# Layer 3's listed experts with a row buffer of eight experts in place of three

## The chip, the cores and the metric

The kernel is one program on one core of a Trainium2 chip. The time is that of the whole program in microseconds (us), the median of several executions. One further execution was recorded by the hardware profiler; its rows are the ones shown here. The engines are TensorE (PE; PEld is its loading of stationary operands), VectorE (DVE), ScalarE (ACT), GpSimd (POOL) and SyncE (SP). Times in rows are us from the first instruction of the profiled execution.

## The reference, cut to what matters

Eight blocks follow each other (four layers, each with an attention or scan block and a feed-forward block), each closed by a residual and a layernorm over tokens of width 128. There are 4096 tokens. The change touches only the last feed-forward block, an expert-choice mixture: each of 8 experts picks the 512 tokens that score best for it, and adds its weighted result to their rows.

```
Sm = jax.nn.softmax(xf @ Wr + br, axis=-1)          # xf: 4096 x 128, E = 8
G_t, idx_t = jax.lax.top_k(Sm.T, k)                 # k = 4096 / 8 = 512
tokens = xf[idx]                                    # gather, 512 rows for each expert
mid = silu(einsum('keh,ehf->kef', tokens, Wu) + bu) # 128 -> 341
out = einsum('kef,efh->keh', mid, W_down) + b_down  # 341 -> 128
y = zeros_like(xf).at[idx].add(G[..., None] * out)  # a token may be picked by several experts
```

## The kernel before

The whole kernel is written as a row of blocks. Within a block every engine has its own hand-written list of instructions, and they meet by counting semaphores; a block ends when all engines have come to its end. The function `listed_experts` is the block of this change. It begins when `token_lists` has put the 4096 token numbers (512 for each expert, as 4 columns of 128) into the tile `listed`. Two tensors lie in DRAM: `x_rows` (name in the profile: l_rows), 4096 rows of 128 values and the 8 weights of the token, 544 bytes each, and `y_sum` (l_sum), 4096 rows of 128, which already holds the residual.

For each expert `e` the work is this chain:

- POOL, `gather(e)`, line 3051: four indirect DMAs, each of which fetches 128 rows into `xs[:, e % RING, j]`. They raise the semaphore `x_in[e % RING]`. From expert RING on, the first of them waits until the expert that used this place of the buffer has been scaled (`scaled`).
- PE, `turn(e)`, line 3077: four transposes of the fetched rows; ACT copies them to `xT` (line 3118).
- PE, `rise(e)`, line 3086: three matmul groups of 512 columns (shown as 6 matmuls), each followed by the Silu of ACT into `hid` (line 3126).
- PE, `fall(e)`, line 3095: 12 products back to width 128 (shown as 24 matmuls). Its result tile `res` has two places, so `fall(e)` waits for the scaling of expert e-2.
- DVE, line 3139: four multiplications by the token weight, which is column D + e of the fetched row, into `ys[:, e % 2]`. `ys` has two places, so from expert 2 on DVE waits until the scatters of expert e-2 have landed (`added`).
- POOL, `scatter(e)`, line 3059: four indirect DMAs that add 128 rows each to `y_sum`. The first of them waits for `scaled` of its own expert and, from expert 1 on, for `added` of all scatters of the experts ahead of it. That second wait is needed because two experts may add to the same row.

PE runs `turn(0)` and then `rise(e)`, `turn(e+1)`, `fall(e)` for each expert. The order on POOL follows from RING, which is 3:

```
for e in range(RING - 1):
    gather(e)
for e in range(E):
    if e + RING - 1 < E:
        gather(e + RING - 1)
    scatter(e)
```

SP waits for all 32 scatters (line 3147) and then loads `y_sum` back into `x_tok` in eight DMAs (line 3148). The layernorm `n7ln` (lines 107 to 143) and the store of the output follow; nothing in them belongs to the change.

Of the kernel before, what the change touches and what calls it, by code (L numbers as in the profile page):

```python
# [17 lines left out]
D = 128  # L18
# [3003 lines left out]
def listed_experts(nc, keep, tag, listed, x_rows, y_sum, weights_in, loads, x_out, rows, up, b_up, down, arrived):  # L3022

    E, RING, ROW = 8, 3, D + 8
    nf, per = len(rows), TG
    RAW = 4
    with ExitStack() as st:
# [121 lines left out]
def layer3_ffn(nc, keep, a):  # L3151
# [6 lines left out]
    with ExitStack() as st:  # L3158
        c = Core(nc, st, "l3f")
        up = c.sb("up", [P, pairs, F])  # L3160
        b_up = c.sb("b_up", [P, pairs, 3])
        down = c.sb("down", [P, pairs, 3, 2, D])
        logits, probs, hot = c.sb("logits", [P, NT * 8]), c.sb("probs", [P, NT * 8]), c.sb("hot", [P, NT * 8])
        listed = c.sb("listed", [P, NT], mybir.dt.int32)
        weights_in, x_out, weights_out = c.sem("weights_in"), c.sem("x_out"), c.sem("weights_out")
        tiles = lambda x: x.rearrange("(t p) d -> p t d", p=P)
        x3 = keep.x_tok[:].rearrange("p (t d) -> p t d", d=D)
        wd = a["L3_ffn_W_down"]
        loads = [(up[:], a["L3_ffn_W_up"].rearrange("g h f -> h g f")),
                 (b_up[:].rearrange("p g k -> p (g k)"), a["L3_ffn_b_up_cols"])]  # L3170
        for f, r in enumerate(rows):
            for g in range(pairs):
                loads.append((down[0:r, g, f], wd[2 * g:2 * g + 2, f * P:f * P + r, :].rearrange("e p h -> p e h")))

        for g in range(pairs):
            loads.append((down[rows[2]:rows[2] + 1, g, 2],
                          a["L3_ffn_b_down"][2 * g:2 * g + 2].rearrange("(o e) h -> o e h", o=1)))
        stores = [(tiles(x_rows[:, 0:D]), x3, x_out), (tiles(y_sum), x3, x_out)]
        router(nc, keep, "l3f", logits, a["L3_ffn_Wr"], a["L3_ffn_br_col"], loads + stores, weights_in)
        softmax8(nc, keep, "l3f", logits, probs)  # L3180
        top_tokens(nc, keep, "l3f", probs, hot, N // E)
        token_lists(nc, keep, "l3f", probs, hot, listed, list_dram, tiles(x_rows[:, D:D + E]), weights_out)
        heights = [P, P, rows[2] + 1]
        listed_experts(nc, keep, "l3f", listed, x_rows, y_sum, weights_in, len(loads), x_out, rows,
                       lambda e, f: up[:, e // 2, f * P:f * P + rows[f]], lambda e, f: b_up[0:rows[f], e // 2, f:f + 1],
                       lambda e, f: down[0:heights[f], e // 2, f, e % 2], keep.arrived)
# [94 lines left out]
```

## Time and profile before

| what | us |
|---|---|
| median of 3 runs | 2784.01 |
| lowest and highest of the 3 runs | 2779.9 and 2786.52 |
| the profiled execution, its own time | 2779.26 |
| its span, first to last instruction | 2777.5 |
| first gather of the block starts | 2636.99 |
| last scatter of the block starts | 2743.54 |
| first load of the sum by SP starts | 2746.82 |

The block with the gathers and scatters is the last 5% of the program. A row of the timeline gives the start, the duration, the engine, the source line, and the output and input of the instruction; in brackets stands how long its engine sat idle ahead of it and what ended that. The word issue there means that no other engine or transfer was waited for. The duration of a DMA on POOL is the time POOL works on issuing it, and the transfer itself lands later.

### The profile page before, as it was taken

The page shows a single profiled execution, that of the slowest core. Times are in us where ns is not written, and L with a number is a line of the kernel's source. Part 1 is how long each engine was busy: PE and PEld are TensorE (multiplying, and loading weights), DVE is VectorE, ACT ScalarE, POOL GpSimd, SP SyncE. Part 2 cuts the span into 40 slices and gives each one's busy share as a digit, 9 for nine tenths or more (in the row PEclk, how much of TensorE's full clock was granted, in tenths as well). Part 3 has the DMA queues.
Part 4 walks back from the last instruction along what each step waited for, and adds up shares of the span by engine and source line. Part 5 has one row for each costly group of instructions (what it writes and reads, how often), then busy time and mean ns, then how long its engine had stood idle before and what let it go on. Part 6 is the DMA issues. An engine that isn't in the chain of part 4 may idle for free. (4 is left out here: it accounts for less than half of the span.)

```text
span 2777.5 us, 62401 instructions
## 1 busy us (share of the span) xinstructions
PE 2213.6 (80%) x20701; PEld 1255.2 (45%) x20702; DVE 1798.2 (65%) x3493; ACT 1351.0 (49%) x2490; POOL 569.7 (21%) x876
## 2 busy tenths in 40 slices
PE   5999999999967996669767689999994898453362
PEld 2333333333345775346545455555552565332242
DVE  7999999999963335279823967777775333584602
ACT  4688888888832333632322357777772232201021
POOL 2222222222200000026300012222222202130073
PEclk8899999999988998859988999999996999775576
DMA  4111111111111000000050010000004111003034
GB/s 145 32 34 34 33 34 34 33 34 33 34 44 31 0 0 0 7 1 0 0 193 31 1 25 19 19 19 19 15 16 141 34 38 39 18 0 91 3 44 80
DMA packets 101768, 97.61 MB, mean 35 GB/s; under 512 B 15568, under 2 KB 76476, under 8 KB 101436
## 3 DMA queue, kind: packets, MB, share of 16 engines
q1 hardware_dynamic: 94012, 88.13, 11.0%
q0 software_dynamic: 7680, 8.53, 1.8%
q8 instruction: 40, 0.66, 0.1%
q14 instruction: 36, 0.29, 0.0%
HBM read 63.71 MB, written 24.53 MB: 32 GB/s over the span
## 5 line engine op out<-in xcount | busy, mean ns | idle before, releaser
L930 DVE TENSOR_REDUCE l0h_negmax<-l0h_s 128x1 f32<-128x1024 f32 x528 | 633.3, 1221 | 43.1 <-PE l0h_s L847 16.1
L917 ACT ACTIVATE l0h_pT<-l0h_s 128x512 f32<-128x512 f32 x1024 | 555.7, 595 | 153.2 <-PE l0h_s L855 153.1
L2202 DVE TENSOR_REDUCE l2a_negmax<-l2a_sc 128x1 f32<-128x1024 f32 x256 | 309.8, 1215 | 135.0 <-PE l2a_sc L2104 135.0
L2182 ACT ACTIVATE l2a_pT<-l2a_sc,l2a_negmax 128x1024 f32<-128x1024 f32 x256 | 285.4, 1115 | 112.1 <-DVE l2a_negmax L2202 112.1
L855 PE MATMUL l0h_s<-l0h_qs,l0h_ks 112*32 112x512 bf16 x4096 | 336.4, 389 | 0.0
L866 PE MATMUL l0h_mix<-l0h_pT,l0h_vs 128*32 128x256 f32 x4096 | 311.5, 380 | 0.0
L2104 PE MATMUL l2a_sc<-l2a_qT,l2a_kT 64*128 64x512 f32 x512 | 254.4, 615 | 1.8 <-issue 1.8
L2104 PE MATMUL l2a_sc<-l2a_qT,l2a_kX 64*128 64x512 f32 x512 | 252.6, 615 | 0.0
L847 PE MATMUL l0h_s<-l0h_ks,l0h_qs 32*128 32x512 bf16 x1056 | 208.9, 393 | 15.7 <-PEq L840 8.5
L816 POOL TENSOR_TENSOR l0h_qs<-l0h_diag,l0h_mcut 16x1024 bf16<-16x1024 bf16 x65 | 138.4, 2128 | 293.2 <-DVE l0h_mcut L940 293.2
L855 PEld LDWEIGHTS l0h_s<-l0h_qs,l0h_ks 112*32 112x32 bf16 x4096 | 99.7, 93 | 180.2 <-ACT l0h_pT L917 106.1
L2068 POOL TENSOR_TENSOR l2a_vs<-l2a_xv,l2a_share 128x128 f32<-128x128 f32 x256 | 102.1, 399 | 357.6 <-DVE l2a_share L2215 357.6
L436 DVE SCALAR_TENSOR_TENSOR x_tok<-l0fex_res,l0f_comb,x_tok 128x128 f32 x256 | 72.0, 344 | 156.9 <-PE l0fex_res L385 156.9
L847 PEld LDWEIGHTS l0h_s<-l0h_ks,l0h_qs 32*128 32x128 bf16 x1056 | 49.8, 91 | 234.4 <-issue 218.3
L414 ACT ACTIVATE l0fex_hid<-l0fex_raw 128x512 f32<-128x512 f32 x128 | 76.4, 597 | 147.6 <-PE l0fex_raw L374 147.6
L2116 PEld LDWEIGHTS l2a_out<-l2a_pT,l2a_vs 128*32 128x32 f32 x4096 | 104.0, 110 | 97.3 <-issue 69.7
L2116 PE MATMUL l2a_out<-l2a_pT,l2a_vs 128*32 128x128 f32 x4096 | 138.6, 276 | 1.0 <-POOL l2a_vs L2068 1.0
L385 PEld LDWEIGHTS l0fex_res<-l0f_w,l0fex_hid 128*128 128x128 f32 x1024 | 123.1, 192 | 26.8 <-issue 26.8
L866 PEld LDWEIGHTS l0h_mix<-l0h_pT,l0h_vs 128*32 128x32 f32 x4096 | 124.6, 110 | 23.2 <-issue 0.7
L374 PE MATMUL l0fex_raw<-x_T,l0f_w 128*128 x256 | 121.1, 601 | 14.7 <-PEq L361 14.7
L385 PE MATMUL l0fex_res<-l0f_w,l0fex_hid 128*128 128x128 f32 x1024 | 123.4, 275 | 0.0
L2104 PEld LDWEIGHTS l2a_sc<-l2a_qT,l2a_kX 64*128 64x128 f32 x512 | 85.5, 186 | 60.3 <-issue 36.2
(669 smaller groups left out, 3500.2 us busy)
## 6 DMA issues: line engine op xcount, KB each, us to landing
l0h_qs<-l_query_parts SPq DMA_DIRECT2D x402, 32.0 KB
l2a_kX<-l2a_kT SPq DMA_DIRECT2D x64, 128.0 KB
l0h_ks<-l_key_parts SPq DMA_DIRECT2D x268, 16.0 KB
l0h_ks<-l_key_parts SPq DMA_DIRECT2D x134, 32.0 KB
l1f_w<-in_L_ffn_e_W SPq DMA_DIRECT2D x1, 4096.0 KB
l1f_wg<-in_L_ffn_e_Wg SPq DMA_DIRECT2D x1, 4096.0 KB
l_query_parts<-l0p_parts SPq DMA_DIRECT2D x8, 384.0 KB, 3.4
l_key_parts<-l0p_parts SPq DMA_DIRECT2D x8, 384.0 KB, 4.0
```

The lines of the kernel that those rows point to most:

```text
L374: ins = nc.tensor.matmul(raw[0:rows[f], place], up(u, f), x, start=True, stop=True)
L385: ins = nc.tensor.matmul(result(u % 2, j), hid[0:w.shape[0], u % 2, f, j * P:(j + 1) * P], w, start=(f == 0), stop=(f == nf - 1))
L816: nc.gpsimd.tensor_tensor(qs[M:FULL, r].rearrange("p (t q) -> p t q", q=P), diag[M:FULL], mcut[M:FULL].unsqueeze(1).to_broadcast([FULL - M ...
L847: ins = nc.tensor.matmul(s1[:, t % 2, o * GW:(o + 1) * GW], qs[group, r, t * P:(t + 1) * P], ks[group, r, o * GW:(o + 1) * GW], start=True ...
L855: ins = nc.tensor.matmul(s2[k * V1:(k + 1) * V1, o], ks[0:FULL, r, t * P + k * V1:t * P + (k + 1) * V1], qs[0:FULL, r, o * GW:(o + 1) * GW ...
L866: ins = nc.tensor.matmul(mix[k * V1:(k + 1) * V1, q, 0:QB], vs[:, q, t], pT[:, t % TR, k * QB:(k + 1) * QB], start=(t == 0), stop=(t == QT ...
L917: nc.scalar.activation(pT[:, t % TR, o * GW:(o + 1) * GW], s2[:, o], ACT.Exp, scale=INV).then_inc(exp_done, 1)
L930: nc.vector.tensor_reduce(negmax[:, q, 0, t:t + 1], s1[:, t % 2], AX.X, ALU.max, negate=True).then_inc(max_done, 1)
L2104: ins = nc.tensor.matmul(sc[:, slot, half * GW:(half + 1) * GW], keys, qT[rows, r], start=True, stop=True)
L2116: ins = nc.tensor.matmul(out[g * VP:(g + 1) * VP, half * P:(half + 1) * P], vs[:, i, j], pT[:, i, j * P:(j + 1) * P], start=(kt == 0 and h ...
L2182: nc.scalar.activation(pT[:, kt % RING], sc[:, slot], ACT.Exp, bias=negmax[:, slot:slot + 1], accum_out=total[:, kt % RING:kt % RING + 1]) ...
L2202: nc.vector.tensor_reduce(negmax[:, slot:slot + 1], sc[:, slot], AX.X, ALU.max, negate=True).then_inc(max_done, 1)
```

## The change

One number is changed: the number of experts for which `xs` has room, from 3 to 8.

```diff
@@ listed_experts
-    E, RING, ROW = 8, 3, D + 8
+    E, RING, ROW = 8, 8, D + 8
```

`xs` grows from 3 x 4 x 136 to 8 x 4 x 136 values of 4 bytes on each partition, that is from 6,528 to 17,408 bytes. There is one semaphore `x_in` for each place of the buffer, so eight in place of three. PE reads `xs[:, e % RING]` and waits for `x_in[e % RING]`, DVE reads the weights from the same place; what they execute stays the same in number and order, and so do ACT and SP. No gather waits for `scaled` any more.

On POOL the order changes, since the loops above run to RING - 1 ahead of the first scatter. The list of POOL's instructions in this block, as a difference (l3fle_xs is `xs`, l_rows is `x_rows`, l_sum is `y_sum`, l3fle_ys is `ys`, xN is how many follow each other):

```order
 L3045 UNCONDITIONAL_BRANCH
-L3051 DMA l3fle_xs<-l_rows,l3f_listed 128x136 x12
-L3059 DMA l_sum<-l3fle_ys,l3f_listed 4096x128 x4
-L3051 DMA l3fle_xs<-l_rows,l3f_listed 128x136 x4
...
-L3059 DMA l_sum<-l3fle_ys,l3f_listed 4096x128 x12
+L3051 DMA l3fle_xs<-l_rows,l3f_listed 128x136 x32
+L3059 DMA l_sum<-l3fle_ys,l3f_listed 4096x128 x32
 L3043 UNCONDITIONAL_BRANCH
```

The five groups of four gathers that stood between the scatters of experts 0 to 5 now stand ahead of the first scatter. The last twelve scatters (experts 5, 6 and 7) had no gather between them before either.

The same place with the waits, for POOL in the kernel before. The names in the brackets are those that the semaphores' numbers had in an earlier block: l0p_v_done is `scaled` here and l0h_s1_ready is `added`.

```order
L3059 DMA l_sum<-l3fle_ys,l3f_listed 4096x128 [waits l0p_v_done]
L3059 DMA l_sum<-l3fle_ys,l3f_listed 4096x128 x3
L3051 DMA l3fle_xs<-l_rows,l3f_listed 128x136 [waits l0p_v_done]
L3051 DMA l3fle_xs<-l_rows,l3f_listed 128x136 x3
L3059 DMA l_sum<-l3fle_ys,l3f_listed 4096x128 [waits l0h_s1_ready,l0p_v_done]
```

And in the changed kernel, POOL again, from the second gather on; here l0h_pv_done is `scaled` and l0h_v_ready is `added`:

```order
L3051 DMA l3fle_xs<-l_rows,l3f_listed 128x136 x31
L3059 DMA l_sum<-l3fle_ys,l3f_listed 4096x128 [waits l0h_pv_done]
L3059 DMA l_sum<-l3fle_ys,l3f_listed 4096x128 x3
L3059 DMA l_sum<-l3fle_ys,l3f_listed 4096x128 [waits l0h_v_ready,l0h_pv_done]
L3059 DMA l_sum<-l3fle_ys,l3f_listed 4096x128 x3
```

The wait for the scatters ahead was there before; what moved is what stands between those scatters and this wait.

## Rows read from the trace of the kernel before

**Rows 1.** POOL timeline, from the block's first gather to the first scatter.

```profile
2636.99 0.99 POOL L3051 DMA_INDIRECT l3fle_xs<-l_rows,l3f_listed  x1 [32.73 <-POOLq L2925]
2638.28 0.97 POOL L3051 DMA_INDIRECT l3fle_xs<-l_rows,l3f_listed  x1 [0.30 <-issue]
2639.55 0.94 POOL L3051 DMA_INDIRECT l3fle_xs<-l_rows,l3f_listed  x1 [0.30 <-issue]
...
2649.54 0.94 POOL L3051 DMA_INDIRECT l3fle_xs<-l_rows,l3f_listed  x1 [0.30 <-issue]
2650.79 0.94 POOL L3051 DMA_INDIRECT l3fle_xs<-l_rows,l3f_listed  x1 [0.30 <-issue]
2655.43 1.64 POOL L3059 DMA_INDIRECT l_sum<-l3fle_ys,l3f_listed  x1 [3.70 <-DVE l3fle_ys L3139]
```

**Rows 2.** POOL timeline, the last scatter of expert 5, then experts 6 and 7.

```profile
2724.26 1.55 POOL L3059 DMA_INDIRECT l_sum<-l3fle_ys,l3f_listed  x1 [0.30 <-issue]
2728.36 1.55 POOL L3059 DMA_INDIRECT l_sum<-l3fle_ys,l3f_listed  x1 [2.55 <-DMA l_sum<-l3fle_ys,l3f_listed]
...
2733.93 1.55 POOL L3059 DMA_INDIRECT l_sum<-l3fle_ys,l3f_listed  x1 [0.30 <-issue]
2737.97 1.55 POOL L3059 DMA_INDIRECT l_sum<-l3fle_ys,l3f_listed  x1 [2.50 <-DMA l_sum<-l3fle_ys,l3f_listed]
...
2743.54 1.55 POOL L3059 DMA_INDIRECT l_sum<-l3fle_ys,l3f_listed  x1 [0.30 <-issue]
```

**Rows 3.** Who waited for whom in the block: us in total, times, longest.

```profile
PE l3fle_turned L3077 <- DMA l3fle_xs<-l_rows,l3f_listed: 37.2, 6, 12.6
POOL l_sum L3059 <- DMA l_sum<-l3fle_ys,l3f_listed: 5.0, 2, 2.5
```

**Rows 4.** POOL timeline, one turn of gathers and scatters between others.

```profile
2663.01 1.01 POOL L3051 DMA_INDIRECT l3fle_xs<-l_rows,l3f_listed  x1 [0.30 <-issue]
...
2668.10 1.61 POOL L3059 DMA_INDIRECT l_sum<-l3fle_ys,l3f_listed  x1 [0.30 <-issue]
...
2675.61 1.01 POOL L3051 DMA_INDIRECT l3fle_xs<-l_rows,l3f_listed  x1 [0.30 <-issue]
```

**Rows 5.** SP timeline, after the scatters.

```profile
2746.82 5.51 SPq L3148 DMA_DIRECT2D x_tok<-l_sum  x8
```

**Rows 6.** Line 3059, the scatters, from issue to landing.

```profile
DMA to landing us min/median/max: 3.2/3.4/4.9
```

**Rows 7.** DVE timeline, the scaling of experts 0 and 1.

```profile
2654.03 1.13 DVE L3139 TENSOR_SCALAR l3fle_ys<-l3fle_res,l3fle_xs 128x128 f32<-128x128 f32 x4 [16.53 <-PE l3fle_res L3095]
2660.32 1.13 DVE L3139 TENSOR_SCALAR l3fle_ys<-l3fle_res,l3fle_xs 128x128 f32<-128x128 f32 x4 [5.17 <-PE l3fle_res L3095]
```

**Rows 8.** Line 3059, only the last scatter of expert 1.

```profile
L3059 POOL DMA_INDIRECT l_sum<-l3fle_ys,l3f_listed x1: 1551/1551/1551, 2673.7 to 2673.7; - x1
DMA to landing us min/median/max: 3.3/3.3/3.3
```

**Rows 9.** Line 3051, the gathers, from issue to landing.

```profile
DMA to landing us min/median/max: 2.5/2.6/2.8
```

**Rows 10.** Busy us by engine in three stretches, then PEclk, DMA share, GB/s.

```profile
2640.00:2652.00 12.00, 7.38 (x22) 3.88 (x23) 0.00 (x0) 3.11 (x5) 8.99 (x10) 0.60 0.25 56
2696.00:2700.00 4.00, 4.00 (x20) 4.00 (x20) 0.00 (x0) 0.37 (x1) 3.39 (x3) 0.50 0.42 36
2728.00:2746.00 18.00, 3.04 (x25) 2.75 (x24) 1.13 (x4) 0.68 (x1) 12.40 (x8) 0.69 0.32 27
```

**Rows 11.** PE timeline: expert 0's turn and rise, then one fall at either clock.

```profile
2643.53 1.08 PE L3077 MATMUL l3fle_turned<-ident,l3fle_xs 128*128 128x128 f32 x4 [12.62 <-DMA l3fle_xs<-l_rows,l3f_listed]
2645.37 4.91 PE L3086 MATMUL l3fle_raw<-l3fle_xT,l3f_up 128*128 128x512 f32 x6 [0.76 <-ACT l3fle_xT L3118]
...
2657.34 2.94 PE L3095 MATMUL l3fle_res<-l3f_down,l3fle_hid 128*128 128x128 f32 x24 [0.34 <-ACT l3fle_hid L3126]
...
2695.54 5.33 PE L3095 MATMUL l3fle_res<-l3f_down,l3fle_hid 128*128 128x128 f32 x24
```

## What the change should do to the time

> **What bounds the kernel now.** The chain that ended last is found too late in the program to help here: it covers only the layernorm at the end. So I read the timeline of POOL first, from the block's first gather to its last scatter. After its first gather POOL is idle for more than 0.3 us at only three places. Ahead of the first scatter it waits 3.70 us for DVE's scaling [rows 1]. Ahead of the scatters of experts 6 and 7 it waits 2.55 and 2.50 us for the landing of the scatters just issued [rows 2, 3]. Everywhere else it goes from one issue to the next with 0.30 us between them [rows 1, 4]. SP's load of the sum starts at 2746.82 [rows 5], which is 3.28 us after the start of the last scatter [rows 2] and so about when that lands [rows 6], and all of the layernorm hangs on it. The block is therefore bound by POOL's issuing, plus those three waits. PE is not the bound: it was through with its turn, rise and fall for experts 0 and 1 in time, and its six waits for gathered rows, 37.2 us, but for the first are waits for gathers that POOL had not yet issued [rows 3].
>
> The durations: a gather takes 0.94 us and its pitch in a row is 2650.79 - 2649.54 = 1.25 us [rows 1]. A scatter takes 1.55 us, pitch 1.86 us, since (2743.54 - 2737.97) / 3 = 1.86 [rows 2]. The sum for 32 of each is 40.0 + 59.5 us, and both orders contain it.
>
> **The change, part by part.**
>
> *What goes (a): the wait ahead of the first scatter.* POOL now issues gathers 13 to 32 where it stood idle. The 32nd ends near 2637.0 + 32 x 1.25 = 2677.0, and expert 0 has been scaled since 2655.2 and expert 1 since 2661.5 [rows 7]. What is saved is 3.70 - 0.30 = 3.40 us.
>
> *What goes (b): the changing between the two kinds.* The first gather after a scatter takes 1.01 us in place of 0.94, and the group of four, up to the first scatter, takes 2668.10 - 2663.01 = 5.09 us [rows 4] against 4 x 1.25 = 4.99. The first scatter after a gather takes 1.61 us in place of 1.55, and the group takes 2675.61 - 2668.10 = 7.51 us [rows 4] against 4 x 1.86 = 7.42. There are five gather groups inside the scatters, and six scatter groups behind gathers, of which one stays. That is 5 x 0.10 + 5 x 0.09 = 0.95, say 1.0 us saved. Its bounds are 0 and 1.2.
>
> *What comes (c): the wait for landing, at five more places.* This is the large term. `scatter(e)` waits until all scatters ahead of it have landed. For experts 1 to 5 this wait was paid in full by the four gathers in between: 5.09 us of issuing [rows 4] lie behind the last scatter, which lands 3.3 us after its start, thus 1.8 us after its end [rows 6, 8]. With the gathers gone from there nothing is left to issue, and POOL stands still, as it does already ahead of experts 6 and 7. The distance from the last scatter of one expert to the first of the next is 2728.36 - 2724.26 = 4.10 us and 2737.97 - 2733.93 = 4.04 us [rows 2], against 1.86 us for neighbours in one group. The price is 2.18 to 2.24 us for each place, and 5 places give 10.9 to 11.2 us, say 11.0.
>
> Could the price be another where experts 1 to 5 stand? The landing time is what decides it. The last scatter of expert 1, with gathers issued right behind it, took 3.3 us [rows 8]; the median of all 32 is 3.4 us and one alone took 4.9 us [rows 6]. So the presence of gathers makes no difference that shows, and I take the price of experts 6 and 7. As far bounds I take a landing as fast as a gather's, 2.5 us [rows 9], which is rival A below, and one as slow as the single 4.9, which would add 5 x 1.5 = 7.5 us; one case in 32 doesn't make it likely, and at one place of five it is 1.5 us.
>
> *The Trainium skill against the row.* Scatters land 3.2 to 3.4 us after the start of their issue, but for one [rows 6]. The Trainium skill, in "DMA: Bandwidth & Descriptors", section "Anatomy of one DMA — SWDGE (gpsimd) path", gives a DMA of GpSimd about 2.0 us fixed and its bytes at 436 GB/s, which is an estimate of 2.15 us for 64 KB. With it in place of 3.35 the five waits would cost 6.0 us less by the page, and the sum would be about +0.6 us. The row is of this very transfer, so the row stands.
>
> *The other engines.* PE, ACT, DVE and SP execute the same lists. PE now gets its rows sooner: the gathers of expert e have landed at about 2637 + 5.0 (e + 1) + 1.7, the last at 2678.7. It runs ahead until expert 4, whose fall must wait for the scaling of expert 2; that needs the place in `ys` of expert 0, whose scatters start at 2677.0 and have landed 5.58 + 3.35 us later, at 2686. From there DVE scales expert e when the scatters of expert e-2 have landed. Its scatter starts only when those of e-1 have landed too, one period of 5.57 + 4.04 = 9.61 us later [rows 2], so 1.13 us of scaling [rows 7] are covered with more than 8 us to spare. If that cover were gone, each of six experts would cost 1.13 us plus a handover.
>
> The larger `xs` (10,880 bytes more) and five more semaphores add no instruction. I cost them at nothing.
>
> **The sum.** 11.0 - 3.4 - 1.0 = +6.6 us. Counted as a timeline it is the same: first scatter at 2677.0; first of expert 1 at 2677.0 + 5.7 + 4.1 = 2686.8; first of expert 7 six periods of 9.61 later, at 2744.5; last scatter 5.57 us on, at 2750.1, against 2743.54 [rows 2], which is +6.6. All behind it is shifted by that. The profiled execution took 2779.26 us and would take 2785.9. It lies 4.75 us under the median of the three runs, 2784.01, and just under the lowest of them. Put on the median, the forecast is **2790.6 us**, slower by 0.24%. 0.2% is 5.6 us, about what a measurement of this kernel can tell from no change. The three runs lie 6.6 us apart, so the sum stands only 1 us above that line, and the same mechanism may well be measured as no change.
>
> **The rivals.**
>
> *A, not slower: scatters alone in the queue land sooner.* The place is the wait ahead of the scatters of experts 1 to 5. If a landing took 2.5 us as the quickest gathers do [rows 9], the distance would be 2.5 + 0.7 = 3.2 us, the price 5 x 1.36 = 6.8 us, and the sum +2.4: **2786.4 us**, within 0.2%. The gain of (a) and (b) wins from a landing under 2.0 us. Against it: experts 6 and 7 had the queue to themselves and waited 2.5 us all the same [rows 2], with the transfers busy at a share of 0.32 [rows 10], and no scatter in the trace was quicker than 3.2 us [rows 6].
>
> With the figure of the Trainium skill weighed above, "DMA: Bandwidth & Descriptors", the same mechanism would give 2784.6 us.
>
> *B, much slower: a long row of gathers backs up.* The kernel before never issues more than 12 in a row. If from the 13th on each had to wait for the landing of the one ahead, the pitch would be 2.6 [rows 9] in place of 1.25, and 20 gathers would cost 27 us: **2817.6 us**. For it speaks only that the trace doesn't show it. Against it: pitch and duration of the 11th and 12th are those of the third [rows 1], a gather has landed before the second or third behind it is out, and the transfers' share in that stretch is 0.25 [rows 10].
>
> *C, slower: PE becomes late.* PE waits more, so its granted clock may stay at the 1.2 GHz level. It was 0.50 of full speed, that level, during the fall that began at 2695.54 [rows 10], and there a turn, a rise and a fall take 1.08 + 4.91 + 5.33 = 11.3 us [rows 11], more than the period of 9.61. But PE is ahead when the scatters start: from the fall of expert 4 at 2687.4 to the start of expert 7's scatter at 2744.5 it has three more experts to do, 5.3 + 3 x 11.3 = 39.2 us of work in 57 us. It decides only from 17 us for an expert. If it did so by 5 us, the time would be **2795.6 us**.
>
> That the change doesn't do what it says is excluded by the order of POOL's instructions: 32 gathers, then 32 scatters.
>
> **How the numbers follow.** The mechanism of the sum has a chance of 0.87. Of that I give 0.51 to a measured slowing of over 0.2% and 0.36 to one within it, because of the spread of the runs and the margin of 1 us. A has 0.08, nearly all within 0.2%; B has 0.03 and C 0.02, both slower. Together: slower 0.56, same 0.42, faster 0.02. For the range I take the terms' own bounds (+5.9 to +7.8: waits of 10.9 to 11.2 us, changing of 0 to 1.2 us) and about 3 us on either side for the median of a few runs, some more at the lower side, as the profiled execution lies lower and A at 2786.4 is to be inside: **2785.0 to 2796.5 us**. A and C are inside; B is outside, and the rest of what is left out is the spread of the runs and slower landings as the one of 4.9 us.
>
> **What would show it.** In POOL's timeline of the changed kernel: 32 gathers at 1.25 us, the last starting near 2675.8; the first scatter at once behind it, with an idle time of 0.3 us and no wait for DVE. The row for POOL's wait on the landing of scatters should hold 7 waits and 17.6 us in place of 2 and 5.0 [rows 3], the last scatter start at 2750.1 and SP's load at 2753.4. DVE's scaling should wait for the landing of scatters six times. A shorter idle time than 2.5 us ahead of the scatters of experts 1 to 5 would speak for A, a pitch above 1.25 from the 13th gather on for B, a wait of POOL for the scaling for C. The prediction is wrong if the distance between the groups isn't 4.1 us, or if something behind SP's load changes its length.

## The result, and the profile after

| | before | after |
|---|---|---|
| median of 8 runs each, us | 2784.69 | 2791.88 |
| lowest and highest | 2779.9 and 2787.52 | 2788.22 and 2794.98 |
| profiled execution, its own time | 2779.26 | 2793.66 |
| its span | 2777.5 | 2791.9 |
| first gather starts | 2636.99 | 2644.72 |
| first load of the sum by SP starts | 2746.82 | 2761.30 |
| from the one to the other | **109.83** | **116.58** |

The ratio is 1.0027, with a 95% interval from 1.0016 to 1.0038: slower, by 7.2 us in the medians. The forecast was 2790.6 us, slower by 6.6. The interval alone would allow anything from 4.5 to 10.6 us.

The two profiled executions lie 14.4 us apart, twice as far as the medians. The table says where: 7.73 us of it have come up before the first gather, where the two programs do the same. Behind SP's first load nothing changes its length: it is 30.68 us to the end of the span before the change and 30.60 after it. Only the stretch from the first gather to SP's first load, the last row of the table, belongs to the change, and it is 6.75 us longer. From here on this stretch is the measure, and I call it the block.

The timeline of POOL after the change. At the end of the gathers and in the first scatters (columns as ahead of [rows 1]):

```profile
2656.02 0.94 POOL L3051 DMA_INDIRECT l3fle_xs<-l_rows,l3f_listed  x1 [0.30 <-issue]
...
2683.49 0.95 POOL L3051 DMA_INDIRECT l3fle_xs<-l_rows,l3f_listed  x1 [0.30 <-issue]
2684.74 1.63 POOL L3059 DMA_INDIRECT l_sum<-l3fle_ys,l3f_listed  x1 [0.30 <-issue]
...
2690.44 1.55 POOL L3059 DMA_INDIRECT l_sum<-l3fle_ys,l3f_listed  x1 [0.30 <-issue]
2694.56 1.56 POOL L3059 DMA_INDIRECT l_sum<-l3fle_ys,l3f_listed  x1 [2.56 <-DMA l_sum<-l3fle_ys,l3f_listed]
...
2700.14 1.55 POOL L3059 DMA_INDIRECT l_sum<-l3fle_ys,l3f_listed  x1 [0.30 <-issue]
2704.13 1.56 POOL L3059 DMA_INDIRECT l_sum<-l3fle_ys,l3f_listed  x1 [2.43 <-DMA l_sum<-l3fle_ys,l3f_listed]
...
2757.95 1.55 POOL L3059 DMA_INDIRECT l_sum<-l3fle_ys,l3f_listed  x1 [0.30 <-issue]
```

The 32 gathers follow each other to the last at the pitch of [rows 1]: (2683.49 - 2656.02) / 22 = 1.25 us, so nothing backs up and rival B falls. The first scatter comes at once, with 0.30 us of idle time where 3.70 stood. Then POOL stops for 2.4 to 2.6 us ahead of each expert, from the second on, as it did ahead of experts 6 and 7 before. A landing as fast as a gather's, rival A, would have shown as a shorter stop. What answers to [rows 3] in the waits of the block:

```profile
DVE l3fle_ys L3139 <- DMA l_sum<-l3fle_ys,l3f_listed: 67.4, 6, 24.7
POOL l_sum L3059 <- DMA l_sum<-l3fle_ys,l3f_listed: 17.5, 7, 2.6
PE l3fle_turned L3077 <- DMA l3fle_xs<-l_rows,l3f_listed: 12.6, 1, 12.6
```

POOL waits seven times and 17.5 us in place of twice and 5.0. PE now waits for gathered rows only once, at the start, where it waited 37.2 us in all. That gain is the one that a reader of PE's waits alone would have counted on; it is worth nothing, because after the first scatter POOL never stands still for what PE and DVE make, neither before the change nor after it. DVE waits six times for the landing of scatters, 67.4 us, where it waited twice before. None of it delays a scatter:

```profile
2703.49 1.13 DVE L3139 TENSOR_SCALAR l3fle_ys<-l3fle_res,l3fle_xs 128x128 f32<-128x128 f32 x4 [8.45 <-DMA l_sum<-l3fle_ys,l3f_listed]
2713.26 1.13 DVE L3139 TENSOR_SCALAR l3fle_ys<-l3fle_res,l3fle_xs 128x128 f32<-128x128 f32 x4 [8.64 <-DMA l_sum<-l3fle_ys,l3f_listed]
```

The first of these rows is expert 3, scaled at 2704.6. Its scatters start at 2713.89, 9.3 us later. The second row is expert 4.

What answers to [rows 6] and [rows 9], first the scatters, then the gathers:

```profile
DMA to landing us min/median/max: 3.2/3.3/4.7
DMA to landing us min/median/max: 2.5/2.5/3.3
```

The one slow landing of 4.7 us belongs to the second scatter of expert 2 (issued at 2705.99). It had landed at 2710.7, before the last of its group (issued at 2709.74), so it cost nothing. Only a slow landing near the end of a group would lengthen a wait.

### The profile page after: what moved, and what is told of

Same layout as the page of the kernel before. It is cut to its first block and busy times, and to the rows that moved or that the text cites. A ratio compares the mean times of both kernels' runs of the same rounds, so it can differ in the third digit from the quotient of the medians.

```text
span 2791.9 us, 62401 instructions
## 1 busy us (share of the span) xinstructions
PE 2218.3 (79%) x20701; PEld 1257.0 (45%) x20702; DVE 1799.5 (64%) x3493; ACT 1351.5 (48%) x2490; POOL 567.9 (20%) x876
## 3 DMA queue, kind: packets, MB, share of 16 engines
q1 hardware_dynamic: 94012, 88.13, 10.9%
```

## The experiments

Theory T is that of the prediction: POOL's issuing bounds the block, and the price is the wait for landing wherever scatters stand next to each other without other work of POOL, less the wait ahead of the first scatter. Against it stand M (the larger buffer costs the time), A (the landing depends on what else is in the queue), and C (PE or DVE would be late next). Each cut of code is a difference against the changed kernel. The block is that of one profiled execution each. All medians are from runs on the same chip as the kernel before beside them.

| kernel | block, us | expected by T | time against before |
|---|---|---|---|
| before | 109.83 | | |
| after | 116.58 | 116.4 | 1.0027 [1.0016, 1.0038] |
| eight places, old order | 109.50 | 109.8 | 1.0002 [0.9993, 1.0011] |
| four places | 108.22 and 108.45 | 108.4 | 1.0000 [0.9991, 1.0009] |
| six places | 112.27 | 112.6 | |
| one gather in each of five gaps | 110.00 | 110.8 | |
| two gathers in each of five gaps | 106.31 | 106.4 | 0.9984 [0.9975, 0.9993] |
| own targets, no wait | 101.11 | 101.2 | |
| plain scatter | 93.59 | a bound only: 116.6 if the adding cost nothing | |

**Eight places, the old order.** The buffer grows as in the change, the order of POOL doesn't.

```diff
-                for e in range(RING - 1):
+                for e in range(2):
                     gather(e)
                 for e in range(E):
-                    if e + RING - 1 < E:
-                        gather(e + RING - 1)
+                    if e + 2 < E:
+                        gather(e + 2)
                     scatter(e)
```

> The buffer of eight experts, but POOL's order as before the change (12 gathers, then four scatters and four gathers in turn). Measure: from the start of the first gather to the start of SP's first load of the sum, 109.8 us before the change and 116.6 us after it. Theory T (the cost is the wait for landing between scatters that have nothing between them, less the wait ahead of the first scatter): 109.8 us, two waits of POOL on the landing of scatters, total time as before within 0.2%. Rival M (the larger buffer, its place in memory or its eight semaphores cost the time): near 116 us.

The block took 109.50 us, and 10 runs gave a median of 2784.24 us against 2784.35 of the kernel before. The waits of POOL are those of before:

```profile
POOL l_sum L3059 <- DMA l_sum<-l3fle_ys,l3f_listed: 4.8, 2, 2.5
POOL l_sum L3059 <- DVE l3fle_ys L3139: 3.6, 1, 3.6
```

M falls: neither the size nor the place of the buffer nor its semaphores cost anything that can be seen. The slowing comes with the order.

**Four places, and six.** One number each.

```diff
-    E, RING, ROW = 8, 8, D + 8
+    E, RING, ROW = 8, 4, D + 8
```

> A buffer of four experts: 16 gathers ahead of the first scatter, four groups of gathers between scatters. T: the wait of 3.4 us ahead of the first scatter goes, one wait of 2.2 us comes (three in all) and one change between the kinds goes (0.2 us): 109.8 - 3.4 + 2.2 - 0.2 = 108.4 us. Rival M, growing with the buffer: 109.8 + 6.8 / 5 = 111.2 us. So by T four is better than three, and better than eight.

> The buffer of four experts again, now timed in rounds. From the first gather to SP's first load it measured 108.2 us against 109.8 before and 116.6 after the change. Theory T: the same stretch at 108.2 us and a total time 1.6 us under the kernel before, which is within 0.2% and can't be told from it. Rival M (size of the buffer): over it.

> A buffer of six experts: 24 gathers first, two groups of gathers between scatters, five waits of POOL for landing. T: against eight, two waits of 2.2 us less and two changes of kinds more (0.4 us): 116.6 - 4.4 + 0.4 = 112.6 us. If the cost came at once with some length of the row of gathers, it would be 116.6 or 108.2.

The blocks took 108.22 us with four (108.45 in the second profile) and 112.27 us with six. POOL's waits for landing were three and five:

```profile
POOL l_sum L3059 <- DMA l_sum<-l3fle_ys,l3f_listed: 7.2, 3, 2.4
```

```profile
POOL l_sum L3059 <- DMA l_sum<-l3fle_ys,l3f_listed: 12.3, 5, 2.5
```

The first row is of four places, the second of six. A buffer of R places has R - 1 such waits, and the block grows by about 2.1 us for each place from four on: 108.2, 112.3, 116.6. With the fourth place the wait ahead of the first scatter is gone, and nothing more can be had by gathering earlier. Of the sizes that were run (three, four, six, eight) four has the shortest block. Its gain of 1.4 to 1.6 us can't be told from nothing in the time, as was expected: 2784.96 us against 2785.16.

**Own targets, no wait.** Each expert adds into a DRAM tensor of its own, so no scatter must wait for the ones ahead. Eight sums are initialized; only the first is loaded back. The sum over the experts is left out. The cut shows only what changes in `scatter`.

```diff
-                    if e:
-                        pool.wait_ge(added, 16 * per * e)
                     for j in range(per):
-                        nc.gpsimd.indirect_dma_start(out=y_sum, out_offset=index(e, j), in_=ys[:, e % 2, j], in_offset=None,
-                                                     compute_op=ALU.add).then_inc(added, 16)
+                        nc.gpsimd.indirect_dma_start(out=y_sums[e], out_offset=index(e, j), in_=ys[:, e % 2, j], in_offset=None,
+                                                     compute_op=ALU.add).then_inc(added[e], 16)
```

> The changed kernel, but each expert's scatters add into a DRAM tensor of their own, so that the wait for the scatters ahead isn't needed and is gone; seven more initial stores are made, and only the first of the eight sums is loaded back (the sum over experts is left out). T: seven waits of 2.2 us go: 116.6 - 15.4 = 101.2 us, 0.3 us between all scatters. Rival C (PE or DVE would be late next): POOL then waits for the scaling of some expert from the fifth on; PE at its lower clock needs about 11 us for an expert against 7.4 us of scatters, its lead is used up about at the last expert, so 101 to 104 us. If POOL's rate or the landing were the limit (scatters closer together land later), the pitch of 1.86 us would grow.

The block took 101.11 us, 15.5 us less than after the change. The whole kernel took 2825.7 us, since the seven more stores put off the first gather to 2692.37 (with eight of them SP's queue is busy for 56.65 us, with the one of the changed kernel for 6.48); that part says nothing here. POOL's waits in the block, and the scatters' landing:

```profile
POOL l_sum L3057 <- issue: 9.8, 32, 0.3
```

```profile
DMA to landing us min/median/max: 3.2/3.3/3.4
```

All 32 scatters are 0.3 us apart; on POOL no wait for a landing is left, and none for DVE. So the seven waits cost 15.5 / 7 = 2.2 us each, and there is nothing hidden behind them: neither PE nor DVE is late even at this speed. That is where C falls. The scatters, with no gap between the groups, land in the same time, so nothing shows that the transfers are at a limit.

**One and two gathers in the gaps.** Eight places, 27 or 22 gathers ahead of the first scatter, and one or two behind the scatters of each of experts 0 to 4. The cut is the version with two; `gathers(first, last)` issues the gathers with these numbers, four of them for each expert.

```diff
-                for e in range(RING - 1):
-                    gather(e)
+                between = 2
+                at = E * per - 5 * between
+                gathers(0, at)
                 for e in range(E):
-                    if e + RING - 1 < E:
-                        gather(e + RING - 1)
                     scatter(e)
+                    if e < 5:
+                        gathers(at, at + between)
+                        at += between
```

> Buffer of eight, 27 gathers ahead of the first scatter and one gather behind the scatters of each of experts 0 to 4. T: the gather lies within the time that the landing takes anyway (4.07 us from scatter to scatter), so each takes 1.25 us off the front and adds nothing but 0.09 us: 116.6 - 5 x 1.16 = 110.8 us, and the idle time of POOL ahead of those scatters is 2.5 - 1.3 = 1.2 us. Rival A (landing depends on what else is in the queue): the distance between the scatters grows over 4.1 us with a gather between them, and less than 5 us is gained.

> Buffer of eight, 22 gathers ahead of the first scatter, then two gathers behind the scatters of each of experts 0 to 4. T: no wait ahead of the first scatter, and two gathers (2.6 us) cover the wait for landing (2.2 us over the usual 0.3) at five of seven places: against after, 5 x 2 x 1.25 = 12.5 us leave the front, 5 x 0.38 us come in where the gathers are longer than the wait, 5 x 0.09 for the change of kinds: 116.6 - 10.2 = 106.4 us, 3.4 us shorter than the kernel before; total faster by 0.1%. Rival: the scatters of expert 6 must wait for its fall, which PE runs behind the transposes of expert 7, whose last rows come only with the fifth pair: then a wait of POOL for the scaling shows ahead of expert 6, up to 3 us.

With one gather between, the block took 110.00 us. The timeline of POOL at the first such place:

```profile
2682.88 1.55 POOL L3058 DMA_INDIRECT l_sum<-l3fle_ys,l3f_listed  x1 [0.30 <-issue]
2684.74 1.01 POOL L3050 DMA_INDIRECT l3fle_xs<-l_rows,l3f_listed  x1 [0.30 <-issue]
2686.98 1.59 POOL L3058 DMA_INDIRECT l_sum<-l3fle_ys,l3f_listed  x1 [1.23 <-DMA l_sum<-l3fle_ys,l3f_listed]
```

From scatter to scatter it is 4.10 us with a gather in between, as it was without (4.12 us, 2690.44 to 2694.56 above). The gather lies wholly in the wait. That is against A. The block is 0.8 us shorter than I expected. I had put down 5 x 0.09 us for the change of kind, and it costs nothing here: the dearer gather lies in the wait, and the groups behind a gather take 5.59 to 5.62 us from first to last scatter, against 5.58 to 5.61 in the changed kernel. The rest is small: the five distances come to 20.16 us in all against 20.39, and SP's load starts 3.26 us behind the last scatter against 3.35.

With two gathers between it took 106.31 us. The last place with gathers and the first without:

```profile
2721.21 1.01 POOL L3050 DMA_INDIRECT l3fle_xs<-l_rows,l3f_listed  x1 [0.30 <-issue]
2722.52 0.98 POOL L3050 DMA_INDIRECT l3fle_xs<-l_rows,l3f_listed  x1 [0.30 <-issue]
2723.80 1.61 POOL L3058 DMA_INDIRECT l_sum<-l3fle_ys,l3f_listed  x1 [0.30 <-issue]
...
2729.47 1.55 POOL L3058 DMA_INDIRECT l_sum<-l3fle_ys,l3f_listed  x1 [0.30 <-issue]
2733.47 1.55 POOL L3058 DMA_INDIRECT l_sum<-l3fle_ys,l3f_listed  x1 [2.45 <-DMA l_sum<-l3fle_ys,l3f_listed]
```

Two gathers cover the landing completely; the two waits that are left stand where no gather is left to issue. The feared wait for expert 6's fall didn't come, but it was near. DVE has expert 6 scaled only at 2731.8, and the last scatter ahead (2729.47, 3.3 us to landing) lands at 2732.8: 1.0 us to spare, where the changed kernel had 9.3 at expert 3. This version beats both kernels by a little: 2779.60 us (median of 11) against 2784.35 before, a ratio of 0.9984 with an interval from 0.9975 to 0.9993. The block is 3.5 us shorter than before; the medians differ by 4.8, and the interval reaches from 1.9 to 7.0 us.

**Plain scatter.** The scatters write and don't add; the sum over experts and the residual are left out.

```diff
-                        nc.gpsimd.indirect_dma_start(out=y_sum, out_offset=index(e, j), in_=ys[:, e % 2, j], in_offset=None,
-                                                     compute_op=ALU.add).then_inc(added, 16)
+                        nc.gpsimd.indirect_dma_start(out=y_sum, out_offset=index(e, j), in_=ys[:, e % 2, j],
+                                                     in_offset=None).then_inc(added, 16)
```

> The changed kernel, but the scatters write their rows instead of adding them (the sum over experts and the residual are left out). It shows what of a scatter's price is the adding. If it is the adding: issue and landing fall to those of a gather, 0.94 and 2.5 us, so the distance between the groups becomes about 3.2 us. If it is the direction (scattered rows in DRAM): they stay at 1.55 and 3.35 us and the stretch at 116.6 us. A value between leaves it open.

The block took 93.59 us. In POOL's timeline the last scatter of expert 0 and the first of expert 1, then the landing of all:

```profile
2689.97 0.96 POOL L3059 DMA_INDIRECT l_sum<-l3fle_ys,l3f_listed  x1 [0.30 <-issue]
2692.94 0.96 POOL L3059 DMA_INDIRECT l_sum<-l3fle_ys,l3f_listed  x1 [2.01 <-DMA l_sum<-l3fle_ys,l3f_listed]
```

```profile
DMA to landing us min/median/max: 2.2/2.2/3.3
```

It is the adding that makes a scatter dear: 1.55 us of issuing against 0.96, and 3.3 us to landing against 2.2. From the last scatter of one group to the first of the next it is 2.97 us (3.2 expected). But the wait between the groups shrinks by a fifth only, to 2.0 us from 2.5, because the landing measured from the end of the issue changes less: 3.3 - 1.55 = 1.75 us against 2.2 - 0.96 = 1.24.

## Why the prediction was right, point by point

- *The bound.* POOL's issuing, with the landing waits. The own-targets kernel shows it: with every wait gone the block is 101.1 us, which is the 32 gathers and 32 scatters (99.5 us), the dearer ones at the first of each kind and the last landing.
- *(a) the wait ahead of the first scatter, -3.4 us.* The idle time fell from 3.70 to 0.30 us. The four-place kernel has this gain with only one wait more.
- *(b) fewer changes of kind, -1.0 us.* In the changed kernel only the first two gathers (0.99, 0.96) and the first scatters of expert 0 (1.63, 1.59) are dear. Counted from the other two terms it was 6.75 - (17.5 - 5.0 - 5 x 0.30) + 3.4 = -0.85 us. So it was put a little too high. That is close to what can be told at all, since the block of one and the same kernel (four places) differed by 0.2 us between two profiles.
- *(c) five more waits, +11.0 us.* 17.5 - 5.0 = 12.5 us of idle time, less 5 x 0.30 us that stand there anyway, is 11.0.
- *What DVE does.* Its six waits for landings (two before the change) lie under the scatters, as worked out: 9.3 us to spare at expert 3.
- *Where the timeline would stand.* The last scatter was put at 2750.1 and SP's load at 2753.4, counted from a first gather at 2637.0. Less the 7.73 us by which everything began later, they were at 2750.2 and 2753.6.

Two figures beside the sum don't come out of its terms. Waits of 10.9 to 11.2 us and changes of 0 to 1.2 us give +6.3 to +7.8, not +5.9 to +7.8. And rival A's price for a wait, 3.2 - 1.86, is 1.34 us and not 1.36. Neither changes the forecast.

Rival C was priced too high, though it had little weight. I took PE's time for an expert from rows at its lower clock, 11.3 us. In the changed kernel PE runs from the fall of expert 0 to the turn of expert 5 with no wait over 0.34 us, at full clock (PEclk 1.00 from 2660 to 2680); its fall of expert 5 and the rise and turn behind it are

```profile
2704.77 4.54 PE L3095 MATMUL l3fle_res<-l3f_down,l3fle_hid 128*128 128x128 f32 x24 [2.18 <-DVE l3fle_ys L3139]
2709.15 2.74 PE L3086 MATMUL l3fle_raw<-l3fle_xT,l3f_up 128*128 128x512 f32 x6
2711.72 0.60 PE L3077 MATMUL l3fle_turned<-ident,l3fle_xs 128*128 128x128 f32 x4
```

together 7.9 us. The fall stands behind a wait and runs for the most part at the 1.2 GHz level, but the rise and the turn run at the other one. The busy time by stretch, then the granted clock (PEclk, the third value from the end):

```profile
2706.50:2708.00 1.50, 1.50 (x9) 1.50 (x8) 0.00 (x0) 0.00 (x0) 1.20 (x2) 0.50 0.33 35
2708.00:2712.30 4.30, 4.30 (x20) 2.53 (x18) 0.00 (x0) 1.75 (x3) 2.99 (x2) 0.94 0.51 43
```

The 4.91 us that I took for the rise were those of expert 0 [rows 11], at the low clock and with waits for ACT in them; here a rise takes 2.74. PE waits for DVE, and not the other way round.

*The Trainium skill's figure.* The page "DMA: Bandwidth & Descriptors" of the Trainium skill, section "Anatomy of one DMA — SWDGE (gpsimd) path", has a fit that gives an estimate of 2.15 us for a DMA of 64 KB. For the plain scatter the trace agrees, with 2.2 us. For the adding scatter it does not, with 3.3 us, and the measured row decided: with the estimate in its place the sum would have been +0.6 us and the sign of the result open.

*Chances and range.* The sum lay 1 us above the line of 0.2%, and the result came out 1.6 us above it. The chance of 0.42 for a result within 0.2% was not idle: it rested on runs that lie some 7 us apart. That the medians came out as near as 7.2 to 6.6 us is in part luck; what bears the mechanism out is the block, 6.75 us.

*A word on the profiled pair.* The prediction noted that the profiled execution of before lay just under the lowest of the runs. In nine profiles of this program, all with the same code up to there (own targets left out), the first gather started between 2637.0 and 2646.0 us. The five profiles with eight places begin at 2643.4 or later, the four others at 2642.9 or earlier. That looks like a cost of the larger buffer, but the runs of the eight places in the old order speak against it: their median over the whole program is 2784.24 us against 2784.35, and the upper end of the interval leaves some 3 us. Where in the earlier layers the spread comes from is not shown.

## What to carry to other kernels

Where one engine issues two kinds of transfers, and one kind must wait for its own landing, the other kind is what fills that wait: moved to the front as a whole it fills the first gap and empties all others, so lay into each gap just as much as covers it (here two gathers of 1.3 us for a wait of 2.2) and put the rest ahead, and look whether the engines fed by what was put off still have time to spare (here 1.0 us). A buffer's depth that also sets how far a loop runs ahead is a change of order and must be priced as one. When a change sits in one stretch, compare that stretch between the profiles, from its first instruction to the one that follows it, and the stretch behind it too: here the spans differed by 14.4 us and the stretch by 6.75, while the medians of 8 runs differed by 7.2.

## What the runs showed of the hardware

In these traces an indirect scatter of 128 rows of 512 bytes costs GpSimd 0.96 us of issuing when it writes and 1.55 us when it adds, and lands 2.2 and 3.3 us after its start (medians). A gather of 128 rows of 544 bytes costs 0.94 us and lands after 2.5 to 2.6. The first two of a kind behind the other kind take 0.02 to 0.09 us more. Neither the landing of adding scatters (median 3.3 to 3.4 us) nor the pitch (1.25 us for gathers, 1.86 for scatters) changed with 32 gathers in a row, with gathers in between, or with 32 scatters in a row.
